# First attention in 64-row tiles with its turns shared out in another order, constants of later stages loaded earlier, and twelve places for gathered rows

## The chip, the cores and the metric

One core of a Trainium2 chip runs the whole program. It has five instruction queues: TensorE (PE, matrix products; PEld is its loading of weights), VectorE (DVE), ScalarE (ACT), GpSimd (POOL) and SyncE (SP), which only issues transfers. The metric is device time in microseconds; the median of three runs is quoted, and a profile is one execution with the hardware profiler on.

## The reference

Two transformer layers in float32 on x of 4 × 1024 × 128 = 4096 tokens:

```
kv, q = x @ Wkv, x @ Wq                    # 16 heads of 64, both rotated by position (rotary); q * 64 ** -0.5
local = layernorm(kv of the token's window of 128 and of the window before)
seg   = layernorm(sum over 16 tokens of softmax(kv @ Wproj) * kv)     # 32 segments in a sequence of 512
x = layernorm(x + softmax(masked q @ [seg, local].T) @ [seg, local] @ Wout + bout)
x = layernorm(x + x @ (ternary weight).T * scale)
x = layernorm(x + attention(x; 16 heads of 8, rotary) @ Wo + bo)
x = layernorm(x + expert chosen by the largest gate(rmsnorm(x)), times its score)
```

Keys and values of the first attention are the same rows, and a query sees 64 segment columns (those of the sequence and padding) and 2 × 128 window columns: 320 in all, called KEYS.

## The kernel before, in words

The program runs in stages, one after the other, with hand-written queues: each engine has its own list of instructions, and the order in that list is the order of execution; a semaphore wait stands in the queue and holds back all that is behind it.

*First attention* (`layer0_attention`), to about 1291 us: 32 tiles of 128 tokens. A tile t has eight turns p, one for each pair of heads. In a turn TensorE writes the scores of two heads into one of two banks `ps_s`: a mask through `identb` (L347), four matmuls with the transposed keys `KT` (L351), two with the segment keys `KG` (L360), each head on all 128 rows of the array with the query in `qT`, 64 rows of it multiplied by a cosine and 64 by a sine table. VectorE takes the maxima (L765), ScalarE the exponentials with their sums (L476), VectorE the reciprocals (L770), GpSimd scales the probabilities (`norm`, L594, behind a tiny instruction on `spare`, L554, that carries a wait), TensorE transposes them (`turn`, L374), ScalarE copies them (L484), and TensorE multiplies them with segment values and values (`values`, L388, L393). Scores of turn p stand in TensorE's queue ahead of the values of turn p − 2 and the transposes of turn p − 1.

Beside its own turns, tile t prepares tile n = t + 1: the `kv` products (L279); the rotation on VectorE (`rotate`, L663 to L665) and GpSimd's sum of its two halves (`add_halves`, L564); the query as 16 matmuls of 128 columns with weights `wqs` that hold each head twice (L289), and VectorE's product with the table `csT` (L669), in four quads; `stats` (L676) and `variance` (L682 to L686) of the layernorm; GpSimd's `deviation` (L65, L67); `normalise` (L692, L694); GpSimd's `gain` (L586); `add_bias` (L704); the softmax of the segments (`weigh` L570, `logits` L709, `seg_shift` L715 and L716, `seg_probs` L722 to L724, `seg_weights` L729), their sums (`seg_sums`), `seg_variance` (L735 to L741), `seg_deviation`, `seg_keys` (L745 to L751), their transpose (`seg_turn`, L327) and `copy_segments` (L760). Keys are transposed two heads at a time (`keys_turn`, L321) and copied by ScalarE (L505) into a ring of three windows. The output projection of the tile before (`out_proj`, L334) and the `residual` (L774) end a tile. kv, q, the segments' small products and the output projection all use the one bank `ps_r`.

*Between the attentions* (`between_attentions`), to about 1440 us: layernorm, ternary product, layernorm, q, k and v of the second attention. *Second attention* (`layer1_attention`), to about 2240 us: scores by pairs of matmuls on 62 or 64 rows (L1377, L1394). *Routing* (`route_and_scatter`), to about 2360 us: output projection with its bias added by a matmul from one row (L1765), layernorm, gate, and the rows scattered to memory in the order of their experts. *Experts* (`run_experts`), from about 2363 to 2532 us: 39 slots of 128 gathered rows; GpSimd issues each slot's gather (L2001) three slots ahead, into one of `XR` places, and waits for the store of the slot that had the place:

```
XR, ZR = 8, 4
if j >= XR:
    pool.wait_ge(y_out[(j - XR) % ZR], 16 * ((j - XR) // ZR + 1))
```

Each of these stages begins with the loads of its constants on SyncE's queue.

Of the kernel before, what the change touches and what calls it, by code (L numbers as in the profile page):

```python
# [32 lines left out]
RING = 3  # L33
# [36 lines left out]
def layer0_attention(nc, ctx, io, res, rows_dram):  # L70
# [5 lines left out]
    def sem(name):  # L76
# [5 lines left out]
    wqs = sb("wqs", [P, H0, P])  # L82
# [5 lines left out]
    csT = sb("csT", [P, N])  # L88
# [7 lines left out]
    qT = sb("qT", [P, 2, H0, P])  # L96
    KT = sb("KT", [P, H0, RING * P])
    KG = sb("KG", [P, H0, NSEG])
    V = sb("V", [P, 2, H0 * DH])
    gV = sb("gV", [P, 2, PAIRS, P])  # L100
    rc, rs = sb("rc", [P, H0, DH]), sb("rs_", [P, H0, DH])
    kvr = sb("kvr", [P, H0, DH])
    wl = sb("wl", [P, H0, DH])
    dif = sb("dif", [P, H0, DH])
# [25 lines left out]
    ps_r = ctx.enter_context(nc.psum_tensor("ps_r", [P, 512], F32))  # L130
    gk_dram = nc.dram_tensor("gk_dram", [H0, NSEG, DH], F32, kind="Internal").ap()
# [23 lines left out]
    q_done = sem("q_done")  # L155
# [5 lines left out]
    keys_ready = sem("keys_ready")  # L161
    kt_copied = sem("kt_copied")
# [15 lines left out]
    gv_landed = [sem(f"gv_landed{k}") for k in range(2)]  # L178
    var_done = sem("var_done")
    dev_done = sem("dev_done")  # L180
    gvar_done = sem("gvar_done")
# [7 lines left out]
    DVE_STEPS = 11  # L189
# [7 lines left out]
             (wqs[:, :, :], io["wqs"]), (csT[:, :], io["csT"])]  # L197
# [15 lines left out]
    def _(sp):  # L213
# [27 lines left out]
        sp.wait_ge(zeroed, 5)  # L241
# [6 lines left out]
        def two_tiles(i):  # L248
            for par in range(2):
                t = i * 2 + par  # L250
                n = t + 1

                sp.wait_ge(q_done, 4 * (t + 1))
# [10 lines left out]
        sp.wait_ge(cleared, 16 * TILES)  # L264
        for par in range(2):
            sp.wait_ge(x_landed[par], 16 * (TILES // 2 + 1))
# [4 lines left out]
    def _(pe):  # L271
        def kv(n, np_, half, turns=0):
            if half == 0:
                pe.wait_ge(x_landed[np_], 16 * (turns + 1))
                if not is_first(n):
                    pe.wait_ge(kg_copied, n)
            else:
                pe.wait_ge(rot_products, 2 * n + 1)
# [3 lines left out]
        def q(n, np_, quad):  # L282

            if quad == 0:
                pe.wait_ge(rot_products, 2 * n + 2)
            else:
                pe.wait_ge(q_done, 4 * n + quad)
            for k in range(4):
                mm = pe.matmul(ps_r[:, k * P:(k + 1) * P], wqs[:, 4 * quad + k, :], xT[:, np_, :],  # L289
                               start=True, stop=True)  # L290
            mm.then_inc(q_ready, 1)

        def logit_turn(n):
            pe.wait_ge(logit_done, n + 1)
            if not is_first(n) and not (isinstance(n, int) and n == 1):
                pe.wait_ge(res_done, n - 1)
            else:
                pe.wait_ge(q_done, 4 * n + 4)
            pe.transpose(ps_r[0:H0, 0:P], logit[:, :], ident[:, :]).then_inc(logit_turned, 1)

        def pk_turn(n):
            pe.wait_ge(pk_done, n + 1)
            pe.matmul(ps_r[:, 0:H0], pk[:, :], ident[0:H0, 0:H0], start=True, stop=True).then_inc(pk_turned, 1)
# [9 lines left out]
        def keys_turn(n, j):  # L313

            if j % 2 == 0:
                pe.wait_ge(vst_done, 2 * n + j // 2 + 1)
            if j or not is_first(n):
                pe.wait_ge(kt_copied, 16 * n + 4 * j)
# [4 lines left out]
            mm.then_inc(keys_ready, 1)  # L323

        def seg_turn(n):
            pe.wait_ge(gk_done, n + 1)
            pe.transpose(ps_r[:, 0:P], gk[:, :, :].rearrange("p a d -> p (a d)"), ident[:, :]).then_inc(gk_turned, 1)  # L327

        def out_proj(t, par):
            if not (isinstance(t, int) and t == TILES - 1):  # L330
                pe.wait_ge(q_done, 4 * t + 12)
# [5 lines left out]
        def scores(t, par, p, slots, w):  # L337
            if p % 2 == 0:
                pe.wait_ge(kt_copied, 16 * t + 4 + 2 * p)
            pe.wait_ge(q_done, 4 * (t + 1))  # L340

# [3 lines left out]
            for a in range(2):  # L345
                h = 2 * p + a
# [7 lines left out]
        def seg_scores(t, par, p):  # L354
            bank = ps_s[p % 2]
            if p == 0:
                pe.wait_ge(kg_copied, t + 1)
            for a in range(2):
                h = 2 * p + a
# [3 lines left out]
        def turn(t, p, keys=None):  # L363
# [3 lines left out]
            if p in (0, 1, 6, 7):  # L367
                pe.wait_ge(kt_copied, 16 * t + {0: 12, 1: 16, 6: 20, 7: 24}[p])
            if keys is not None:
                keys_turn(*keys)  # L370
# [6 lines left out]
        def values(t, par, p, turns):  # L377
# [6 lines left out]
            if p % 2 == 0 and (p or not is_first(t)):  # L384
# [3 lines left out]
            pe.matmul(ps_o[:, at:at + P], gV[:, par, p, :], pT[:, 4 * P:5 * P], start=True, stop=False,  # L388
                      skip_group_check=True)
            for s in range(2):  # L390
                for a in range(2):
                    h = 2 * p + a
                    mm = pe.matmul(ps_o[DH * a:DH * a + DH, at:at + P], V[:, (par + 1 + s) % 2, h * DH:(h + 1) * DH],  # L393
# [5 lines left out]

        kv(0, 0, 0)  # L400
        kv(0, 0, 1)
        for quad in range(4):
            q(0, 0, quad)
        logit_turn(0)
        pk_turn(0)
        seg_sums(0)
        keys_turn(0, 0)
        keys_turn(0, 1)
        seg_turn(0)
        pe.wait_ge(zeroed, 8)  # L410
        pe.wait_ge(late, ALL_LATE)

        def two_tiles(i):
            for par in range(2):
                t = i * 2 + par
                n, np_ = t + 1, 1 - par
                slots = (t + RING - 1) % RING, t % RING
                for p in range(PAIRS):
                    if p == 5:
                        logit_turn(n)  # L420
                    scores(t, par, p, slots, t % WIN)
                    if p:
                        seg_scores(t, par, p)
                    if p == 1:
                        kv(n, np_, 1)
                    elif p == 2:
                        q(n, np_, 1)
                    elif p == 3:
                        q(n, np_, 3)
                    elif p == 6:  # L430
                        pk_turn(n)
# [4 lines left out]
                    if p == 0 and not is_first(t):  # L436
                        seg_turn(t)
                    if p == 0 and is_first(t):
                        keys_turn(t, 2)
                    elif p == 0:  # L440
                        turn(t - 1, PAIRS - 1, (t, 2))
                    else:
                        turn(t, p - 1, {1: (t, 3), 6: (n, 0), 7: (n, 1)}.get(p))
                    if p == 0:
                        seg_scores(t, par, p)
                    if p == 0:
                        kv(n, np_, 0, i + par)
                    elif p == 1:
                        q(n, np_, 0)
                    elif p == 2:  # L450
                        q(n, np_, 2)
                    elif p == 3 and not is_first(t):
                        out_proj(t - 1, np_)
                    elif p == 6:
                        seg_sums(n)

# [3 lines left out]
        seg_turn(TILES)  # L460
        last = TILES - 1
        values(last, 1, PAIRS - 2, None)
        turn(last, PAIRS - 1)
        values(last, 1, PAIRS - 1, None)
        pe.wait_ge(kg_copied, TILES + 1)
# [3 lines left out]
    def _(act):  # L469
# [29 lines left out]
        def copy_keys(n, slot, j):  # L499


            act.wait_ge(keys_ready, 4 * n + j + 1)
            for a in range(2):
                for to in range(2):
                    act.activation(KT[DH * to:DH * to + DH, 4 * j + a:4 * j + 4:2, bass.ds(slot * P, P)],  # L505
                                   ps_k[DH * a:DH * a + DH, :].rearrange("p (k t) -> p k t", k=2), ACT.Copy
                                   ).then_inc(kt_copied, 1)


        act.wait_ge(zeroed, 8)  # L510
        seg_exp(0)
        copy_keys(0, 0, 0)
        copy_keys(0, 0, 1)

        def two_tiles(i):
            for par in range(2):
                t = i * 2 + par
                n = t + 1
                for p in range(PAIRS):
                    if p == 5:  # L520
                        seg_exp(n)
                    exps(t, p)
# [8 lines left out]
                    if p < 2:  # L531
                        copy_keys(t, t % RING, 2 + p)
                    elif p >= 6:
                        copy_keys(n, n % RING, p - 6)

# [7 lines left out]
    def _(pool):  # L543
        for n, fill in enumerate((KT[:, :, :], KG[:, :, :], V[:, :, :], gV[:, :, :, :], st[:, :, :])):
            pool.memset(fill, 0.0).then_inc(zeroed, 1)
        pool.wait_ge(zeroed, 5)
# [18 lines left out]

        def weigh(n):
# [6 lines left out]
        def deviation(n):  # L573
            pool.wait_ge(var_done, n + 1)
            pool_rsqrt(pool, row(sm, 7), row(sm, 5), eps[:, :], power[:, :], eps_added, 2 * n + 1).then_inc(dev_done, 1)

        def seg_deviation(n):
            pool.wait_ge(gvar_done, n + 1)
            pool_rsqrt(pool, gsm[:, 1:2], gmv[:, 1:2], eps[:, 0:1], power[:, 0:1], eps_added, 2 * n + 2).then_inc(gdev_done, 1)

        def gain(n, half):
            pool.wait_ge(cen_done, n + 1)
# [26 lines left out]
        add_halves(0, 1)  # L609
        deviation(0)  # L610
        weigh(0)
# [1635 lines left out]
```

## Time and profile before

| what | us |
|---|---|
| median of 3 runs (2536.19 to 2538.01) | 2537.79 |
| the profiled execution | 2534.41 |
| its span | 2532.6 |
| PE busy | 2162.4 (85%) |
| DVE busy | 1745.0 (69%) |
| ACT busy | 1274.4 (50%) |
| POOL busy | 1049.8 (41%) |

The span runs from the first instruction to the last. Busy time of an engine over the whole span mixes stages: PE stands at nine tenths and more in nearly all slices of both attentions, and at 4 to 7 tenths in the second stage, the routing and the experts. The mean granted clock of TensorE is 0.934 of full speed. A time is quoted as `start us, us`: the row's first instruction, and the length of the row.

### The profile page before, as it was taken

To read this page: it belongs to the slowest core of one execution; us is meant where nothing else is said; L and a number is where in the kernel's file an instruction comes from. 1 tells how busy PE (TensorE), PEld (TensorE's weight loads), DVE (VectorE), ACT (ScalarE), POOL (GpSimd) and SP (SyncE) were. 2 spreads that over 40 slices of the span, in tenths; PEclk is the share of its full clock that TensorE was granted. 3 is DMA by queue.
4 is the path that set the end of the run, shared out by engine and by line. 5 is a ranking of instruction groups with operands and counts; after the bars stand their busy time and mean duration, and the time that the engine had idled before them with its cause. 6 is when DMAs were issued, how large, how long until landed. Compare 5 with 4: busy or idle time off the path is not lost. (4 is left out here: it accounts for less than half of the span.)

```text
span 2532.6 us, 49965 instructions
## 1 busy us (share of the span) xinstructions
PE 2162.4 (85%) x15162; PEld 1450.3 (57%) x15162; DVE 1745.0 (69%) x4280; ACT 1274.4 (50%) x2668; POOL 1049.8 (41%) x1574
## 2 busy tenths in 40 slices
PE   3999999999999999999956489999999999976575
PEld 2787877877877777878733243333333333335343
DVE  3666666666766666666647589999989999724454
ACT  1555555555555565555521016676666667730232
POOL 3766756666666666666633300000000000014565
PEclk9999999999999999999967659999999999975799
DMA  3011110110110110110111331121121120021111
GB/s 120 24 46 36 31 45 27 41 45 23 44 45 23 44 45 22 45 45 22 45 48 66 84 50 18 20 34 19 24 29 19 24 29 2 2 116 46 55 49 34
DMA packets 102920, 100.43 MB, mean 40 GB/s; under 512 B 48309, under 2 KB 89144, under 8 KB 102176
## 3 DMA queue, kind: packets, MB, share of 16 engines
q1 hardware_dynamic: 98160, 87.60, 13.9%
q0 software_dynamic: 4656, 11.49, 1.5%
q8 instruction: 59, 0.97, 0.2%
q14 instruction: 45, 0.37, 0.1%
HBM read 48.53 MB, written 50.46 MB: 39 GB/s over the span
## 5 line engine op out<-in xcount | busy, mean ns | idle before, releaser
L1489 DVE TENSOR_REDUCE cmax<-ps_q 128x1 f32<-128x512 f32 x1024 | 640.3, 682 | 71.2 <-PE ps_q L1377 70.8
L1341 ACT ACTIVATE pT<-ps_t 128x1024 f32<-128x1024 f32 x512 | 495.9, 1023 | 291.1 <-PE ps_t L1394 291.0
L476 ACT ACTIVATE pr<-ps_s,nmax 128x320 f32<-128x320 f32 x512 | 265.5, 523 | 415.5 <-DVE nmax L765 414.1
L1377 PE MATMUL ps_q<-ka,qa 62*128 62x512 f32 x1024 | 396.9, 494 | 53.9 <-DMA ka<-parts_dram 27.1
L1377 PEld LDWEIGHTS ps_q<-ka,qa 62*128 62x128 f32 x1024 | 165.2, 191 | 390.7 <-DVE cmax L1489 328.8
L594 POOL TENSOR_SCALAR pr<-pr,prec 128x320 f32<-128x320 f32 x512 | 316.1, 629 | 0.0
L1314 POOL COPY vg<-v 128x36 f32<-128x36 f32 (+1 forms) x128 | 20.8, 221 | 695.4 <-PE ps_o L1405 695.1
L351 PE MATMUL ps_s<-KT,qT 128*128 (+1 forms) x2048 | 307.9, 277 | 0.0
L351 PEld LDWEIGHTS ps_s<-KT,qT 128*128 128x128 f32 x2048 | 283.1, 192 | 19.4 <-issue 13.0
L554 POOL TENSOR_TENSOR spare<-spare 128x1 f32<-128x1 f32 x321 | 104.9, 327 | 417.2 <-DVE prec L770 414.8
L1405 PE MATMUL ps_o<-pT,vg 128*32 128x512 f32 x2048 | 274.1, 607 | 0.5 <-ACT pT L1341 0.3
L765 DVE TENSOR_REDUCE nmax<-ps_s 128x2 f32<-128x640 f32 x256 | 209.3, 817 | 67.4 <-PE ps_s L360 66.9
L1394 PE MATMUL ps_t<-qa,ka 64*128 64x512 f32 x1024 | 241.6, 417 | 8.4 <-DMA qa<-mT 6.0
L374 PE MATMUL ps_xg<-ident,pr 128*128 128x128 f32 x1280 | 191.3, 281 | 23.6 <-POOL pr L594 23.5
L505 ACT ACTIVATE KT<-ps_xg 64x256 f32 (+1 forms) x520 | 195.9, 377 | 19.3 <-PE ps_xg L321 9.9
L484 ACT ACTIVATE prT<-ps_xg 128x640 f32<-128x640 f32 x256 | 179.9, 703 | 41.7 <-PE ps_xg L374 39.4
L374 PEld LDWEIGHTS ps_xg<-ident,pr 128*128 128x128 f32 x1280 | 142.8, 142 | 48.0 <-POOL pr L594 28.8
L393 PE MATMUL ps_o<-prT,V 128*64 128x128 f32 x2048 | 168.8, 286 | 0.0
L347 PE MATMUL ps_s<-masks,identb 128*128 (+1 forms) x512 | 154.5, 302 | 0.0
L289 PE MATMUL ps_r<-xT,wqs 128*128 128x128 f32 x1056 | 147.1, 283 | 4.2 <-DVE qT L669 2.4
L360 PE MATMUL ps_s<-KG,qT 128*128 128x64 f32 x1024 | 146.1, 266 | 0.1
L1394 PEld LDWEIGHTS ps_t<-qa,ka 64*128 64x128 f32 x1024 | 126.7, 187 | 32.6 <-ACT pT L1341 25.2
(246 smaller groups left out, 3418.3 us busy)
## 6 DMA issues: line engine op xcount, KB each, us to landing
rows_dram<-blank SPq DMA_DIRECT2D x32, 1032.0 KB, 5.7
gV<-gk_dram SPq DMA_DIRECT2D x66, 128.0 KB, 2.9
parts_dram<-part SPq DMA_DIRECT2D x16, 512.0 KB, 3.1
qa<-parts_dram SPq DMA_DIRECT2D x128, 64.0 KB
ka<-parts_dram SPq DMA_DIRECT2D x128, 64.0 KB
w<-in_w SPq DMA_DIRECT2D x2, 2048.0 KB, 10.5
xT<-in_xT SPq DMA_DIRECT2D x34, 64.0 KB, 4.8
b<-in_b SPq DMA_DIRECT2D x1, 2048.0 KB, 17.2
```

Of the source, the lines that this page charges most:

```text
L351: pe.matmul(bank[:, a, at:at + P], qT[:, par, h, :], KT[:, h, bass.ds(slot * P, P)], start=False, stop=False)
L374: mm = pe.transpose(ps_xg[:, k * P:(k + 1) * P], r[:, at:at + P], ident[:, :])
L476: e = act.activation(pr[:, p % 2, a * KEYS:(a + 1) * KEYS], ps_s[p % 2][:, a, 0:KEYS], ACT.Exp, bias=nmax[:, p % 2, a:a + 1], scale=1.0, a ...
L484: act.activation(prT[:, p % 2, :], ps_xg[:, 0:5 * P], ACT.Copy).then_inc(p_copied, 1)
L505: act.activation(KT[DH * to:DH * to + DH, 4 * j + a:4 * j + 4:2, bass.ds(slot * P, P)], ps_k[DH * a:DH * a + DH, :].rearrange("p (k t) -> ...
L594: s = pool.tensor_scalar(r, r, prec[:, p % 2, a:a + 1], 1.0, ALU.mult, ALU.mult)
L765: dve.tensor_reduce(nmax[:, p % 2, :], ps_s[p % 2][:, :, 0:KEYS], AX.X, ALU.max, negate=True).then_inc(max_done, 1)
L1341: act.activation(pT[:, step % 2, 2 * k:2 * k + 2, :], ps_t[k][:, :, :], ACT.Exp, scale=SCALE1).then_inc(t_exp, 1)
L1377: pe.matmul(ps_q[bank(s, (kind, c))][:, :], qa[r, hg, a // 2, k * P:(k + 1) * P], ka[r, hg, a // 2, h * 512:(h + 1) * 512], start=True, st ...
L1394: mm = pe.matmul(ps_t[k][:, a, :], ka[r, hg, k, kb * P:(kb + 1) * P], qa[r, hg, k, h * HALF:(h + 1) * HALF], start=True, stop=True)
L1405: mm = pe.matmul(ps_o[32 * a:32 * a + 32, :], vg[:, hg % 2, kb, a, :], pT[:, step % 2, a, :], start=(kb == 0), stop=(kb == KB - 1), skip_g ...
L1489: dve.tensor_reduce(cmax[:, a, k, h:h + 1], ps_q[bank(s, (kind, c))][:, :], AX.X, ALU.max, negate=True).then_inc(unit_read, 1)
```

## The change

*First attention, arithmetic.* The query is now made like the keys: two matmuls of 512 columns with `wq`, a rotation on VectorE (`rotate_query`, two halves of three instructions), a sum on GpSimd (`add_query`), transposes two heads at a time (`query_turn`) and a copy by ScalarE with the scale. Queries and keys stand as pairs, one head in rows 0 to 63 and the other in rows 64 to 127 of `qT` and `KT`; the segment keys stand in the same tile beside two windows, so a head's scores are one matmul of 320 columns on 64 rows. One ScalarE copy a turn takes the transposed pair of pairs; the segment values' matmul is written as two of 64 columns.

```diff
-                for k, slot in enumerate(slots):
-                    at = LOCAL[a] + k * P
-                    pe.matmul(bank[:, a, at:at + P], qT[:, par, h, :], KT[:, h, bass.ds(slot * P, P)],
-                              start=False, stop=False)
...
-                mm = pe.matmul(bank[:, a, GLOB[a]:GLOB[a] + NSEG], qT[:, par, h, :], KG[:, h, :], start=False, stop=True)
...
+                rows = slice(DH * a, DH * a + DH)
+                at = (KLOC, 0)[a]
...
+                mm = pe.matmul(bank[:, a, 0:KEYS], qT[rows, par, p, :], KT[rows, p, at:at + KEYS],
+                               start=False, stop=True)
...
-            pe.matmul(ps_o[:, at:at + P], gV[:, par, p, :], pT[:, 4 * P:5 * P], start=True, stop=False,
-                      skip_group_check=True)
+            for a in range(2):
+                pe.matmul(ps_o[DH * a:DH * a + DH, at:at + P], gV[:, par, p, a * DH:(a + 1) * DH], pT[:, 4 * P:5 * P],
+                          start=True, stop=False, skip_group_check=True)
...
-        def q_mult(n, np_, w, quad):
-            dve.wait_ge(q_ready, 4 * n + quad + 1)
-            dve.tensor_tensor(qT[:, np_, 4 * quad:4 * quad + 4, :], ps_r[:, :].rearrange("p (h t) -> p h t", h=4),
-                              csT[:, bass.ds(w * P, P)].unsqueeze(1).to_broadcast([P, 4, P]),
...
+        def rotate_query(n, w, half):
+            dve.wait_ge(q_ready, 2 * n + half + 1)
...
+            dve.tensor_tensor(rcq[:, hs, :], r, c, ALU.mult)
+            dve.tensor_tensor(rsq[:, hs, 0:h], r[:, :, h:DH], s0, ALU.mult)
+            dve.tensor_tensor(rsq[:, hs, h:DH], r[:, :, 0:h], s1, ALU.mult).then_inc(q_products, 1)
...
+        def add_query(n, half):
+            pool.wait_ge(q_products, 2 * n + half + 1)
...
+            pool.tensor_tensor(qr[:, hs, :], rcq[:, hs, :], rsq[:, hs, :], ALU.add).then_inc(qr_done, 1)
...
+        def copy_turn(t, p, own, other):
+
+            act.wait_ge(turn_ready, 8 * t + p + TURNS + 1)
...
+            act.activation(dst, ps_k.rearrange("p (k t) -> p k t", k=2), ACT.Copy, scale=scale).then_inc(turn_copied, 1)
```

*First attention, order.* The jobs for the next tile are dealt to the turns anew. VectorE: rotate in turns 0 and 1, rotate_query after the reciprocals of 0 and 4, stats in 1 and 2, variance in 2 (before: 3), residual and logits in 3, normalise in two halves in 5 (before: whole, in 4), add_bias in 6 and 7. The epsilon is added by VectorE, so GpSimd's deviation is one instruction. GpSimd: add_halves in turns 0 and 1, weigh in 1, add_query in 2 and 5, deviation in 3, gain in 5 and 6, seg_deviation in 6 (before: 7). TensorE: the output projection at the end of turn 2 (before: 3).

TensorE's queue before, one turn with query work (tile 0, turn 2); ps_s is the scores' bank, ps_r the shared bank, ps_xg the bank of transposes, ps_o that of the outputs:

```order
L347 MATMUL ps_s<-masks,identb 128x320
L351 MATMUL ps_s<-KT,qT 128x128 x2
L347 MATMUL ps_s<-masks,identb 128x320
L351 MATMUL ps_s<-KT,qT 128x128 x2
L360 MATMUL ps_s<-KG,qT 128x64 x2
L289 MATMUL ps_r<-xT,wqs 128x128 x4
L388 MATMUL ps_o<-prT,gV 128x128
L393 MATMUL ps_o<-prT,V 64x128 x4
L374 MATMUL ps_xg<-ident,pr 128x128 x5
L289 MATMUL ps_r<-xT,wqs 128x128 x4
```

And after, a turn with query work (tile 0, turn 4):

```order
L366 MATMUL ps_s<-masks,identb 128x320 x2
L375 MATMUL ps_s<-KT,qT 128x320 x2
L405 MATMUL ps_o<-prT,gV 64x128 x2
L410 MATMUL ps_o<-prT,V 64x128 x4
L304 MATMUL ps_r<-ident,logit 16x128
L331 MATMUL ps_xg<-ident,qr 128x128 x2
L390 MATMUL ps_xg<-ident,pr 128x128 x5
L295 MATMUL ps_r<-wq,xT 128x512
```

The two masks stand together ahead of two wide matmuls on 64 rows, and the query stands once, at the turn's end, with a transposing pair beside the probabilities.

VectorE's queue before, around turn 4 of a tile (nmax the maxima, prec the reciprocals, dif and cen the normalising, smax and e the segments' softmax):

```order
L765 TENSOR_REDUCE nmax<-ps_s 128x2
L709 TENSOR_REDUCE logit<-wl 128x16
L770 RECIPROCAL prec<-psums 128x2
L692 TENSOR_TENSOR dif<-kvr,sm 128x1024
L694 TENSOR_TENSOR cen<-dif,sm 128x1024
L715 TENSOR_REDUCE smax<-ps_r 16x8
L716 TENSOR_TENSOR e<-ps_r,smax 16x128
L765 TENSOR_REDUCE nmax<-ps_s 128x2
```

And after, around turns 5 and 6:

```order
L796 TENSOR_REDUCE nmax<-ps_s 128x2
L759 TENSOR_TENSOR wg<-ps_r,segsel 128x128
L801 RECIPROCAL prec<-psums 128x2
L722 TENSOR_TENSOR dif<-kvr,sm 128x512
L724 TENSOR_TENSOR cen<-dif,sm 128x512
L722 TENSOR_TENSOR dif<-kvr,sm 128x512
L724 TENSOR_TENSOR cen<-dif,sm 128x512
L796 TENSOR_REDUCE nmax<-ps_s 128x2
L734 TENSOR_TENSOR vst<-vn,lb 128x512
L801 RECIPROCAL prec<-psums 128x2
```

Normalise stands one turn later, in halves, and the first add_bias stands a turn later, ahead of the reciprocals.

GpSimd's queue before, from the deviation on (spare and pr are the norm, sm the deviation, vn the gain):

```order
L65 TENSOR_TENSOR sm<-sm,eps 128x16
L67 TENSOR_TENSOR sm<-sm,power 128x16
L554 TENSOR_TENSOR spare<-spare 128x1
L594 TENSOR_SCALAR pr<-pr,prec 128x320 x2
L586 TENSOR_TENSOR vn<-cen,lg 128x512
L554 TENSOR_TENSOR spare<-spare 128x1
L594 TENSOR_SCALAR pr<-pr,prec 128x320 x2
L586 TENSOR_TENSOR vn<-cen,lg 128x512
```

And after, from the norm of turn 5 on (qr the query's sum, gsm the segments' deviation):

```order
L564 TENSOR_TENSOR spare<-spare 128x1
L611 TENSOR_SCALAR pr<-pr,prec 128x320 x2
L603 TENSOR_TENSOR vn<-cen,lg 128x512
L581 TENSOR_TENSOR qr<-rcq,rsq 128x512
L564 TENSOR_TENSOR spare<-spare 128x1
L611 TENSOR_SCALAR pr<-pr,prec 128x320 x2
L68 TENSOR_TENSOR gsm<-gmv,eps 128x1
L70 TENSOR_TENSOR gsm<-gsm,power 128x1
L603 TENSOR_TENSOR vn<-cen,lg 128x512
```

The query's sum stands between the first gain and the norm of turn 6, and the segments' deviation ahead of the second gain.

*Later stages.* A class `Constants` holds tiles, their loads and a semaphore; the constants of the second stage are loaded during the first attention, those of the routing during the second attention. The bias bo is added to x2 by GpSimd in the second attention, after its first values, in place of the matmuls from one row. The gathered rows get twelve places.

```diff
+        for dst, src in mid.loads:
+            sp.dma_start(dst, src).then_inc(mid.landed, 16)
         sp.wait_ge(blank_set, 1)
...
         place(-1, 0)
+        for dst, src in tail.loads:
+            sp.dma_start(dst, src).then_inc(tail.landed, 16)
...
         values(0, 0)
+        pool.wait_ge(tail.landed, 16 * len(tail.loads))
+        for g in range(4):
+            pool.tensor_tensor(x2[:, 8 * g:8 * g + 8, :], x2[:, 8 * g:8 * g + 8, :],
+                               tail.tiles["bo"][:, :].unsqueeze(1).to_broadcast([P, 8, D]), ALU.add)
...
-                for b in range(2):
-                    pe.matmul(ps_p[:, b * 512:b * 512 + 512], ones[0:1, :],
-                              bo[0:1, :].unsqueeze(1).to_broadcast([1, 4, D]), start=True, stop=False,
-                              skip_group_check=True)
...
-        XR, ZR = 8, 4
+        XR, XS, ZR = 12, 8, 4
```

## Rows read from the trace of the kernel before

**Rows 1.** One line of the code (the residual): what released it, times, first to last start

```profile
L774 DVEq FUSED_REGOPS  x30: 75/84/100, 151.3 to 1262.3; - x30
```

**Rows 2.** Windows: length, busy us of PE, PEld, DVE, ACT, POOL, granted clock, DMA

```profile
1207.33:1245.32 37.99, 35.30 (x305) 30.16 (x305) 25.53 (x70) 21.20 (x61) 25.10 (x37) 1.00 0.13 37
323.50:327.00 3.50, 3.50 (x13) 2.28 (x12) 1.10 (x3) 0.82 (x3) 0.00 (x0) 0.52 0.21 47
```

**Rows 3.** Timeline of PE, one turn: start us, us, engine, line, operation, tiles

```profile
1218.29 0.30 PE L347 MATMUL ps_s<-masks,identb 128*128 x1
1218.42 0.61 PE L351 MATMUL ps_s<-KT,qT 128*128 x4
...
1219.45 0.56 PE L360 MATMUL ps_s<-KG,qT 128*128 128x64 f32 x4
1219.84 1.11 PE L289 MATMUL ps_r<-xT,wqs 128*128 128x128 f32 x8
1220.79 0.39 PE L388 MATMUL ps_o<-prT,gV 128*128 128x128 f32 x2
...
1221.69 0.77 PE L374 MATMUL ps_xg<-ident,pr 128*128 128x128 f32 x5
1222.29 1.95 PE L334 MATMUL ps_r<-wout,oT 128*128 128x128 f32 x16
```

**Rows 4.** Timeline of PE, a tile's end; idle time before and its releaser in brackets

```profile
1243.56 0.33 PE L327 MATMUL ps_r<-ident,gk 128*128 128x128 f32 x1 [1.43 <-DVE gk L751]
```

**Rows 5.** Timeline of PE in the second attention

```profile
1847.69 0.40 PE L1394 MATMUL ps_t<-qa,ka 64*128 64x512 f32 x2
1847.93 0.39 PE L1377 MATMUL ps_q<-ka,qa 62*128 62x512 f32 x1
```

**Rows 6.** Timeline of DVE in one tile

```profile
1208.40 0.69 DVE L663 TENSOR_TENSOR rc<-ps_r,cosn 128x512 f32<-128x512 f32 x1 [0.25 <-PE ps_r L279]
...
1209.67 0.16 DVE L770 RECIPROCAL prec<-psums 128x2 f32<-128x2 f32 x1
...
1227.94 1.22 DVE L692 TENSOR_TENSOR dif<-kvr,sm 128x1024 f32<-128x1024 f32 x1
1229.20 1.24 DVE L694 TENSOR_TENSOR cen<-dif,sm 128x1024 f32<-128x1024 f32 x1
...
1240.17 0.17 DVE L770 RECIPROCAL prec<-psums 128x2 f32<-128x2 f32 x1 [1.20 <-ACT pr L476]
```

**Rows 7.** Timeline of POOL in the same tile

```profile
1222.36 0.21 POOL L554 TENSOR_TENSOR spare<-spare 128x1 f32<-128x1 f32 x1 [0.52 <-DVE prec L770]
1222.55 1.05 POOL L594 TENSOR_SCALAR pr<-pr,prec 128x320 f32<-128x320 f32 x2
...
1228.10 1.11 POOL L554 TENSOR_TENSOR spare<-spare 128x1 f32<-128x1 f32 x1 [1.19 <-DVE prec L770]
1229.19 2.08 POOL L594 TENSOR_SCALAR pr<-pr,prec 128x320 f32<-128x320 f32 x2
1231.23 1.27 POOL L586 TENSOR_TENSOR vn<-cen,lg 128x512 f32<-128x512 f32 x1
```

**Rows 8.** Timeline of PE, its first instruction

```profile
13.27 1.22 PE L279 MATMUL ps_r<-wkv,xT 128*128 128x512 f32 x1 [13.27 <-DMA csT<-in_csT]
```

**Rows 9.** Timeline of DVE, the start of the second stage

```profile
1298.83 0.28 DVE L1068 TENSOR_REDUCE ws<-w 128x1 f32<-128x128 f32 x1 [7.58 <-DMA w<-in_w]
```

**Rows 10.** The page's slices, POOL and TensorE's clock, tenths in 40 slices

```profile
POOL 3766756666666666666633300000000000014565
PEclk9999999999999999999967659999999999975799
```

**Rows 11.** Timeline of PE, the start of the routing

```profile
2246.91 1.97 PE L1761 MATMUL ps_i<-ident_d,inter 128*128 128x128 f32 x8 [6.95 <-DMA rowid<-in_rowid]
2248.81 3.78 PE L1765 MATMUL ps_p<-bo,ones_d 1*128 1x512 f32 x4
```

**Rows 12.** Waits in the experts' stage: waiter, releaser, us in total, times, longest

```profile
POOL xg L2001 <- DMA out<-yo,xg: 32.5, 30, 1.9
```

More of the change, by code:

```diff
@@ L264, in _ @@
         sp.wait_ge(cleared, 16 * TILES)
+        sp.wait_ge(mid.landed, 16 * len(mid.loads))
         for par in range(2):
@@ L777, in _ @@
         dve.wait_ge(consts, ALL_CONSTS)
-        dve.wait_ge(zeroed, 8)
+        dve.wait_ge(zeroed, 7)
         own = Tally(dve, dve_step, 0)
         rotate(0, 0, 0)
+        rotate_query(0, 0, 0)
         rotate(0, 0, 1)
-        for quad in range(4):
-            q_mult(0, 0, 0, quad)
         stats(0, 0)
@@ L788, in _ @@
         seg_shift(0, own)
-        normalise(0, own)
+        rotate_query(0, 0, 1)
+        normalise(0, 0, own)
+        normalise(0, 1, own)
         seg_probs(0, own)
@@ L806, in two_tiles @@
                 for p in range(PAIRS):
-                    if p == 0 and not is_first(t):
-                        copy_segments(t, t % WIN)
-                    elif p == 4 and not is_first(t):
-                        residual(t - 1)
+                    maxima(t, p)
+                    if p == 0:
+                        rotate(n, w, 0)
+                    elif p == 1:
+                        rotate(n, w, 1)
+                    elif p == 2:
+                        mark = own.done(stats(n, 1))
+                    elif p == 4:
+                        seg_shift(n, own)
@@ L828, in two_tiles @@
                     recips(t, p)
-                    if p == 1:
-                        q_mult(n, np_, w, 0)
+                    if p == 0:
+                        rotate_query(n, w, 0)
+                    elif p == 1:
                         stats(n, 0)
                     elif p == 2:
-                        q_mult(n, np_, w, 2)
-                        mark = own.done(stats(n, 1))
+                        variance(n, own, mark)
                     elif p == 3:
-                        variance(n, own, mark)
+                        if not is_first(t):
+                            residual(t - 1)
+                        logits(n)
@@ L837, in two_tiles @@
                     elif p == 4:
-                        normalise(n, own)
+                        rotate_query(n, w, 1)
+                        seg_probs(n, own)
                     elif p == 5:
-                        add_bias(n, 0)
+                        normalise(n, 0, own)
+                        normalise(n, 1, own)
                     elif p == 6:
+                        seg_variance(n, own)
+                    elif p == 7:
+                        copy_segments(n, n % WIN)
                         add_bias(n, 1)
-                    elif p == 7:
-                        seg_keys(n, own)
@@ L2148, in output_and_experts, with __init__, load @@
             part(step)
+class Constants:
+    def __init__(self, nc, ctx, name, shapes):
+        self.tiles = {k: ctx.enter_context(nc.sbuf_tensor(f"{k}_{name}", shape, F32)) for k, shape in shapes.items()}
+        self.landed = ctx.enter_context(nc.semaphore(f"{name}_landed"))
+        self.loads = []
+    def load(self, key, src):
+        dst = self.tiles[key]
+        self.loads.append((dst[:, :, :] if key == "wqk" else dst[:, :], src))
 def build(nc, io, out):
+    SLOTS = TILES + E - 1
     with ExitStack() as ctx:
@@ L2188, in _tables @@
         before = np.full((P, P), -1e30 if w == 0 else 0)
-        slots = [before, own]
+        slots = [own, before] if w % 2 == 0 else [before, own]
         segs = np.where(w * P + q > SEG * np.arange(NSEG)[None] + SEG - 1, 0, -1e30)
```

402 lines of the change are left out of this document (196 added, 206 removed).

## The prediction

> **What bounds the kernel now.** I read the windows and the line of the clock first, then the period of the first attention, then TensorE's timeline in one tile, then VectorE's and GpSimd's beside it, and last the waits at the stage borders.
>
> The first attention (A) runs to about 1291 us, half the span; its period is the pitch of the residual's releases, (1262.3 − 151.3)/29 = 38.31 us a tile [rows 1]. In a tile without a disturbance TensorE is busy 35.30 of 37.99 us, VectorE 25.53, GpSimd 25.10 [rows 2]: TensorE bounds it, and the others wait for it. The reader is to see in its timeline how one turn is filled [rows 3]: masks .13, the scores of a head pair 1.55 from the first mask to the next work (1218.29 to 1219.84), a quad of q .95 (1219.84 to 1220.79), values .90 (1220.79 to 1221.69), five turns of probabilities .60 (1221.69 to 1222.29). At the tile's end it waits 1.43 us for the segment keys [rows 4].
>
> **The change part by part.**
>
> *Scores.* Today a turn has two masks (.27), four 128-column matmuls and two of 64 columns (.39 from 1219.45 to 1219.84), so the four take 1.55 − .27 − .39 = .89, or .45 for the 256 columns of a head. The new form streams 320 columns a head from 64 rows: .45 × 320/256 = .56. Two matmuls on the two halves of the rows start 4 ns or so apart in the second attention and take .24 together (1847.69 to 1847.93) [rows 5], so I let the two heads run beside each other: .27 + .56 + .1 = .93 a turn, .62 less, 5.0 us a tile. Bounds: not beside each other gives 1.39 (1.3 us less a tile).
>
> *Query.* Four quads of .95 go (3.8); two matmuls of the same 512 columns come (1.9) and eight transposes, whose pitch by the five of [rows 3] is .12 (1.0): 0.9 less. The values' segment matmul becomes two of 64 columns: +.1 to .2 a tile. TensorE loses about 5.7 us a tile: if that were all of it, 37.99 − 5.7 = 32.3.
>
> One more change of tile shape comes into each turn (64 rows for the scores, then 64 columns for the values). The record of a mask lasts .30 and the next work starts .13 after it, so .17 overlaps; a full stop there would cost .17 × 8 = 1.4 us a tile of TensorE's time, below what is free by then.
> The Trainium skill, TensorEngine Tiling (Array Packing), section Key Properties, says that changing the tiling mode drains TensorE, while different tiles load and multiply in parallel; the second half agrees with the 4 ns of [rows 5], the first speaks against the change and would give the 1.4 us above.
>
> *VectorE* becomes the floor. Its 25.53 us a tile gain about .6 (two query rotations of three instructions, pitch 1.27 as 1208.40 to 1209.67 [rows 6], for four products of q; one small addition in the variance). Between maxima and reciprocals it idles 1.20 behind the exponentials when it has no job there (at 1240.17) [rows 6]; the new order has a full job there in turns 0, 1, 2 and 7, none in 3, and short ones in 4 to 6, so about 1.2 + .7 + .9 + .5 = 3.3 stays idle. With small gaps, 30.0 us a tile, for TensorE now has less (28 to 29).
>
> *Waits on TensorE in the new order.* The q of the first half stands at the end of turn 0, behind scores .93, kv .95, values .90 and turns .60 + .25; rotate_query is reached some 1.2 us before it. The second kv shares its one bank with that q (wait .5); the first statistics wait for GpSimd's add (.6); the residual for the output projection, now one turn earlier (.7); the second q (.45); the segment keys' turn at the tile's end (.5, as today's 1.43 [rows 4] shortened by the earlier deviation). Sum 4.0: 34.0 us a tile.
>
> *VectorE and GpSimd stopping each other.* The small instruction ahead of a norm takes .21 and the norm 1.05 alone; beside the normalising of 1.22 and 1.24 they take 1.11 and 2.08 [rows 6, 7]. The new order has normalise in two halves (four instructions) against norm(5), variance against weigh, norm(2) and add_query, add_bias(0) and seg_keys against gain, add_query and seg_deviation. A GpSimd addition of 512 columns is 1.27 [rows 7], so one hit costs up to that. Not one: 34.0. At the three places where the order makes it likely (normalise, add_bias(0), seg_keys), .9 each: 36.7. Everywhere: 38.4, and with 1.2 more for stretches at the lower clock, 39.6. I take the middle of 34.0 and 39.6, 36.8, since rows 6 and 7 show the loss and not which engine is first in the new order. Of 38.31 that is −1.5 us × 32 tiles = −48 (bounds −138 and +41).
> The Trainium skill, SBUF — State Buffer, section SBUF: two separate sides, calls the port pair of VectorE and GpSimd an exclusive lock that one of them holds for a whole instruction while the other fully blocks; [rows 7] agrees (1.11 for .21). By it alone every meeting counts, which is the rival of 39.6 below.
>
> *Prologue.* TensorE starts at 13.27, waiting for the last constants [rows 8]; the table csT and half of the query weights are gone, and the four quads in a row become two matmuls between the kv ones: −6 (0 to −10).
>
> *Second stage.* Its first VectorE work waits 7.58 us for w [rows 9], which now lands during A: 0 to −7.6, as GpSimd's fills there may be next: −4. The SyncE loads stand ahead of A's loop, whose DMA share is .13 [rows 2]: nothing. The four additions of bo on GpSimd in the second attention: nothing, since GpSimd's slices stand at 0 there [rows 10]; without that cover 4 × 2.5 us, each as two additions of 512 columns [rows 7].
>
> *Routing.* TensorE waits 6.95 us for rowid [rows 11]; now only the fills are ahead: −5 (0 to −6.95). The four pairs of bias matmuls go; the first takes 3.78 at the lower clock [rows 11]. As the projection also waits for the copy of the turned rows, I take 2.3 each of 0 to 3.8: −9. Together −14 (0 to −22).
>
> *Experts.* GpSimd waits 32.5 us in 30 gathers for the place's store of eight slots before, 1.9 at the most [rows 12]; twelve slots back has landed four slots of 169/39 = 4.3 us earlier (the stage from 2363 to 2532), so all of it goes, and GpSimd's own work, the matmuls and the chain of a slot are next: −25 of the 32.5 (0 to −32.5).
>
> *Sum.* Against the profiled execution of 2534.4 (span 2532.6): −48 − 6 − 4 − 14 − 25 = −97, so 2437. The median of the runs shown is 2537.8, 3.4 above it: 2441.
>
> **The rivals.**
>
> 1. *The engines hardly meet.* A goes to 34.0 a tile: 32 × 2.8 more, about 2351. For it: TensorE's 5.7 us and a VectorE floor of 30.0; against it: rows 6 and 7, where one meeting already cost about 2 us of GpSimd.
> 2. *The lock in full.* 39.6 a tile: +41 in A, the rest as above: 2441 + 90 = 2531, within .3% of before. For it: [rows 7]; against: two meetings of one pair overlap, and a norm has a turn of slack. The page on SBUF speaks for this one.
> 3. *Slower: TensorE's clock.* In the stretch of 323.50 to 327.00, TensorE works without a gap and is granted .52, the lower of its two levels (1.2 GHz) [rows 2]; what the engine did before was a wait at the tile's end. In the slices of the second stage and of the routing, where it has gaps all the time, the clock is at 5 to 7 tenths [rows 10]. The new A leaves TensorE idle a fifth of the time, before 7%. If the clock fell in most tiles for most of a tile, its 28.5 us would become up to 57; each stretch of 3.5 us at the lower level costs 1.7 when TensorE is the one waited for. The other terms give 49, so it decides from 38.31 + 49/32 = 39.8 us a tile; at 41 it would be 2441 + 32 × 4.2 = 2575. Against: in the second attention and the experts it stays at 9 in most slices.
> 4. *The two heads don't run beside each other.* 1.39 instead of .93 a turn: +3.7 us of TensorE a tile, of which VectorE's floor hides half, +2: 2505. Against: [rows 5], though those are narrow forms of one pass.
> 5. *The places aren't what GpSimd lacks.* E keeps its 25: 2466. It stays inside the first forecast's own range.
>
> **How the numbers follow.** Forecast (A between 35.2 and 38.2, fifth rival included) 2390 to 2490, chance .46; first rival .24; second .13; third .09; fourth .08. The range that leaves out the outer fifth: 2340 to 2535, which reaches to a full gain of A with 33.6 a tile and just short of before. A measurement of this kernel can tell .2% (5 us) from no change. The third rival is slower in .07 and near before in .02; the second, spread ±20 about 2531, gives .02 within and .01 slower; the rest is faster: .88 faster, .04 same, .08 slower.
>
> **What would show it.** Period of the residual at 36.8 (34 to 39.6); scores of a turn at .9 to 1.0 from mask to values, the two heads' matmuls starting together (fourth rival: 1.4); norm(5) and the small instruction ahead of it lengthened beside normalise; the clock of A at .95 or more (third rival: below .8); no wait for w, rowid or out ahead of a gather. The forecast is wrong in kind if TensorE stays busy over 90% of a tile or VectorE idles over 8 us in it.

## The result, and the profile after

The changed kernel takes 2503.4 us (four runs, 2500.7 to 2504.0) against 2537.7: a ratio of 0.9865, 95% interval 0.985 to 0.9879. It is faster by 34 us (1.3%), where 97 were forecast, and lies inside the range of 2340 to 2535.

By the borders of the stages in the two profiled executions (end of VectorE's last instruction of each), whose spans are 30.5 us apart, every stage gains but the one that was rewritten:

| stage | before, us | after, us | difference | forecast |
|---|---|---|---|---|
| first attention, with its prologue | 1291.3 | 1305.2 | +13.9 | −54 |
| between the attentions | 143.6 | 142.3 | −1.3 | −4 |
| second attention | 805.7 | 805.0 | −0.7 | 0 |
| routing | 116.4 | 100.8 | −15.6 | −14 |
| experts | 175.6 | 148.8 | −26.8 | −25 |

The period of the first attention answers to [rows 1]; the line is again the residual's, from its releases, first to last start:

```profile
L805 DVEq FUSED_REGOPS  x30: 69/81/100, 145.3 to 1278.4; - x30
```

(1278.4 − 145.3)/29 = 39.07 us a tile, .76 more than before; the first release comes 6.0 us earlier. The prologue itself gives 8.3, as the first maxima of all start at 51.1 us where they started at 59.5. Where the time of a tile goes is in the windows (length, busy us of PE, PEld, DVE, ACT and POOL, granted clock, DMA), for one whole tile from turn 3 to turn 3, its turns 5 to 7, and the start of turn 0 of the next:

```profile
1198.90:1237.99 39.09, 31.40 (x225) 18.38 (x225) 28.82 (x75) 17.46 (x53) 25.45 (x38) 0.91 0.12 36
1207.33:1219.90 12.57, 7.91 (x67) 4.86 (x67) 10.43 (x20) 6.46 (x20) 8.59 (x11) 0.96 0.00 0
1219.90:1225.10 5.20, 4.98 (x15) 1.89 (x17) 2.27 (x6) 1.21 (x5) 2.39 (x5) 0.50 0.30 74
```

Against [rows 2], TensorE is busy 3.9 us less in a tile and VectorE 3.3 us more, though only .6 of new instructions were forecast for it. TensorE has gaps in turns 5 to 7, and then works almost without a gap in turn 0 at half its clock. Its timeline over that border, and the same work two turns later:

```profile
1219.93 0.48 PE L349 MATMUL ps_r<-ident,gk 128*128 128x128 f32 x1 [2.32 <-DVE gk L781]
1220.59 0.71 PE L366 MATMUL ps_s<-masks,identb 128*128 x2 [0.19 <-issue]
1221.23 1.44 PE L375 MATMUL ps_s<-KT,qT 64*128 64x320 f32 x4
1222.60 2.07 PE L287 MATMUL ps_r<-wkv,xT 128*128 128x512 f32 x2
...
1231.96 0.43 PE L366 MATMUL ps_s<-masks,identb 128*128 x2
1232.32 0.81 PE L375 MATMUL ps_s<-KT,qT 64*128 64x320 f32 x4
1233.20 0.44 PE L405 MATMUL ps_o<-prT,gV 128*64 128x128 f32 x4
```

The wait at the tile's end has grown from 1.43 [rows 4] to 2.32 us, and behind it the scores take 1.44 where they take .81 in turn 2. In this profile the clock stands at .92 from 200 to 1200 us; taken tile by tile it is .87 to .96, so it falls in every one.

The second reading is VectorE's timeline beside GpSimd's, of the same tile:

```profile
1210.66 0.93 DVE L722 TENSOR_TENSOR dif<-kvr,sm 128x512 f32<-128x512 f32 x1
1211.62 0.90 DVE L724 TENSOR_TENSOR cen<-dif,sm 128x512 f32<-128x512 f32 x1
...
1213.79 1.63 DVE L734 TENSOR_TENSOR vst<-vn,lb 128x512 f32<-128x512 f32 x1 [0.53 <-POOL vn L603]
...
1217.88 1.25 DVE L775 TENSOR_SCALAR g<-g,gmv,gsm 128x64 f32<-128x64 f32 x1 [0.20 <-POOL gsm L70]
...
1235.57 1.30 DVE L710 TENSOR_TENSOR sm<-st 128x16 f32<-128x16 f32 x1
```

```profile
1211.96 1.70 POOL L603 TENSOR_TENSOR vn<-cen,lg 128x512 f32<-128x512 f32 x1
1213.62 1.26 POOL L581 TENSOR_TENSOR qr<-rcq,rsq 128x512 f32<-128x512 f32 x1
1215.58 0.19 POOL L564 TENSOR_TENSOR spare<-spare 128x1 f32<-128x1 f32 x1 [0.71 <-DVE prec L801]
...
1217.81 1.26 POOL L603 TENSOR_TENSOR vn<-cen,lg 128x512 f32<-128x512 f32 x1
...
1234.46 2.36 POOL L587 TENSOR_TENSOR wl<-kvr,wproj 128x1024 f32<-128x1024 f32 x1
```

The last three VectorE instructions each start inside one of GpSimd's (the query's sum, the second gain, weigh) and end .05 to .54 us behind it: 1213.62 + 1.26 = 1214.88 and 1215.42; 1219.07 and 1219.13; 1236.82 and 1236.87. Where they meet no GpSimd instruction they take .69 and .31 (below) and .18 (the kernel before, 1222.23), so I read .94, .94 and 1.12 as waits that the profile counts as busy. GpSimd was not late itself: behind the query's sum it waited .71 for VectorE's reciprocals (1215.58). The first two rows are the second half of normalise, beside the norm of turn 5; the first half took .69 and .71. The first gain, behind that norm, took 1.70 for 1.26.

In the later stages the waits are gone as forecast. VectorE at the start of the second stage, and TensorE at the start of the routing (answering to [rows 9, 11]):

```profile
1311.31 0.29 DVE L1083 TENSOR_REDUCE ws<-w_mid 128x1 f32<-128x128 f32 x1 [6.08 <-POOL eps_b L992]
```

```profile
2253.25 1.97 PE L1770 MATMUL ps_i<-ident_tail,inter 128*128 128x128 f32 x8 [1.34 <-POOL nowhere L1702]
```

Both now wait for GpSimd, which fills constant tiles (eps_b, nowhere). In the second stage this wait is only 1.5 us shorter than the one for w, in the routing 5.6 shorter than the one for rowid.

### The profile page after: what moved, and what is told of

Its sections match the earlier page's. It is cut to its first block and busy times, and to the rows that moved or that the text cites. A ratio compares the mean times of both kernels' runs of the same rounds, so it can differ in the third digit from the quotient of the medians.

```text
span 2502.1 us, 43809 instructions
## 1 busy us (share of the span) xinstructions
PE 2032.1 (81%) x12944; PEld 1087.1 (43%) x12944; DVE 1861.7 (74%) x4445; ACT 1152.6 (46%) x2407; POOL 1109.9 (44%) x1610
## 5 line engine op out<-in xcount | busy, mean ns | idle before, releaser
L611 POOL TENSOR_SCALAR pr<-pr,prec 128x320 f32<-128x320 f32 x512 | 297.4, 594 | 0.0
L564 POOL TENSOR_TENSOR spare<-spare 128x1 f32<-128x1 f32 x321 | 90.0, 280 | 385.4 <-DVE prec L801 385.4
L796 DVE TENSOR_REDUCE nmax<-ps_s 128x2 f32<-128x640 f32 x256 | 208.6, 815 | 31.5 <-PE ps_s L375 31.4
L375 PE MATMUL ps_s<-KT,qT 64*128 64x320 f32 x1024 | 223.6, 514 | 5.4 <-DVE KT L791 5.3
L405 PE MATMUL ps_o<-prT,gV 128*64 128x128 f32 x1024 | 118.5, 311 | 74.3 <-ACT prT L491 41.2
L390 PEld LDWEIGHTS ps_xg<-ident,pr 128*128 128x128 f32 x1280 | 149.8, 144 | 38.0 <-POOL pr L611 37.6
L405 PEld LDWEIGHTS ps_o<-prT,gV 128*64 128x64 f32 x1024 | 53.3, 142 | 237.5 <-issue 97.5
L410 PEld LDWEIGHTS ps_o<-prT,V 128*64 128x64 f32 x2048 | 129.6, 145 | 0.0
L287 PE MATMUL ps_r<-wkv,xT 128*128 128x512 f32 x132 | 105.9, 895 | 25.8 <-DVE rsq L699 14.9
L366 PE MATMUL ps_s<-masks,identb 128*128 (+1 forms) x512 | 116.5, 311 | 3.3 <-issue 3.0
```

What stands on the lines that cost most here:

```text
L375: mm = pe.matmul(bank[:, a, 0:KEYS], qT[rows, par, p, :], KT[rows, p, at:at + KEYS], start=False, stop=True)
L390: mm = pe.transpose(ps_xg[:, k * P:(k + 1) * P], r[:, at:at + P], ident[:, :])
L410: mm = pe.matmul(ps_o[DH * a:DH * a + DH, at:at + P], V[:, s, h * DH:(h + 1) * DH], pT[:, (2 * a + s) * P:(2 * a + s + 1) * P], start=Fals ...
L611: s = pool.tensor_scalar(r, r, prec[:, p % 2, a:a + 1], 1.0, ALU.mult, ALU.mult)
L796: dve.tensor_reduce(nmax[:, p % 2, :], ps_s[p % 2][:, :, 0:KEYS], AX.X, ALU.max, negate=True).then_inc(max_done, 1)
```

## The experiments

Theories for the 39.07 us: the *clock* (TensorE's lower level in turn 0) and the *lock* (VectorE's instructions standing behind GpSimd's). A tile's period below is from each run's own residual line, as above; each ratio is to runs of the kernel before that were made beside it (medians 2533.3 to 2537.7). Where a turn's length is given, it runs from its maxima to the next turn's, as the mean over 26 tiles.

| run | time, us | ratio to before, 95% interval | period, us | clock, 200 to 1200 us |
|---|---|---|---|---|
| the change | 2503.4 | 0.985 to 0.9879 | 39.07 | .92 |
| e2_addq | 2462.1 | 0.9681 to 0.9713 | 37.85 | .95 |
| e5_fill | 2458.6 | 0.9679 to 0.9717 | 37.47 | .98 |
| e10_weigh | 2438.3 | 0.961 to 0.9646 | 37.00 | .96 |
| e6_fill_addq | 2425.0 | 0.9544 to 0.9579 | 36.28 | 1.00 |
| e7_order | 2405.5 | 0.9465 to 0.9503 | 35.87 | .98 |
| e8_order_fill | 2400.5 | 0.9451 to 0.9483 | 35.67 | 1.00 |
| e9_order_fill8 | 2377.8 | 0.937 to 0.9402 | 35.02 | .99 |
| e3_late | 2488.7 | 0.9795 to 0.9828 | 38.28 | .99 |
| e4_eight | 2530.9 | 0.9961 to 0.9981 | 38.95 | .92 |

**The later stages alone (e3_late).** The first attention of before, with the loads of the second stage's constants on its SyncE queue, and all the rest of the change.

> The first attention of before with everything else of the change: constants of the later stages ahead of time, bo added by GpSimd, twelve places. By the borders of the stages in the two traces (the second stage -1.3, the second attention -.7, routing -15.6, experts -26.8) it takes 44 us less than before, 2493 us, faster than the whole change; then the new first attention alone costs time (+10 to +14). Rival: the later stages gain only since the first attention hands over otherwise; then it stands at 2503 or above.

2488.7 us: 48 less than before, where the borders say 44, and 15 less than the whole change. The later parts give their gain without the new first attention, and the new first attention costs time.

**Eight places (e4_eight).**

```diff
-        XR, XS, ZR = 12, 8, 4
+        XR, XS, ZR = 8, 8, 4
```

> The changed kernel with eight places for gathered rows. If the wait for a place's store is what the twelve take away, the experts' stage is 26.8 us longer again, 2530 us (rival: the shorter stage comes from the earlier constants, and eight places cost under 5 us, 2507).

2530.9 us, 27.5 more. GpSimd's wait in the experts' stage (us in total, times, longest) is back as in [rows 12], and in the changed kernel there is no such row:

```profile
POOL xg L2004 <- DMA out<-yo,xg: 31.4, 30, 1.9
```

The stage takes 175.2 us against 148.8, so of 31.4 us of waiting 26.4 were its length.

**The second sum of the query in the next tile (e2_addq).** One instruction moves in GpSimd's queue, with the wait of rotate_query taken for each half apart.

```diff
                     elif p == 5:
                         gain(n, 0)
-                        add_query(n, 1)
...
                     if p == 0:
+                        if not is_first(t):
+                            add_query(t, 1)
                         add_halves(n, 0)
...
-                dve.wait_ge(qr_done, 2 * n)
+                dve.wait_ge(qr_done, 2 * n - 1 + half)
```

> The changed kernel with the second sum of the query (GpSimd, 1.26) moved from turn 5 to turn 0 of the next tile, ahead of add_halves; nothing else. Theory of the lock: the first add_bias of turn 6 takes .69 instead of 1.63, and a tile falls by .9, to 38.2, the kernel to 2474 us. Theory of the clock: the .9 only lengthens the waits behind it in turn 7, the clock still falls in each tile, and a tile falls by .4 at most, to 2490 us.

2462.1 us; 1.22 us less a tile, more than either theory said. The add_bias is free, its 1.63 being .69:

```profile
1215.44 0.69 DVE L735 TENSOR_TENSOR vst<-vn,lb 128x512 f32<-128x512 f32 x1 [0.53 <-POOL vn L603]
```

The lock's .94 is there: turn 6 takes 3.54 us for 4.40. The rest lies in turns 7 and 0, which are .17 and .21 shorter, and the clock rises from .92 to .95; that the clock is the reason for this rest was not shown.

**A fill at the tile's end (e5_fill, e6_fill_addq).** Transposes whose output nobody reads stand ahead of the segment keys' turn, in TensorE's wait.

```diff
                     elif p == 7:
+                        pe.wait_ge(gm_done, n + 1)
+                        for _ in range(18):
+                            pe.transpose(ps_g, ident[:, :], ident[:, :])
                         seg_turn(n)
```

> The changed kernel with 18 transposes more a tile whose output nobody reads, ahead of the segment keys' turn at the tile's end, where TensorE waits 2.32 us (1.9 us of work). Theory of the clock: the lower clock of turn 0 in every tile (scores 1.44 for .81, kv 2.07 for 1.02, values .97 for .61) makes a tile 2.3 us longer; the clock of the first attention stays above .97 and a tile takes 36.8, the kernel about 2430 us. Rival of the lock: VectorE and GpSimd stopping each other sets the tile's length; the clock rises, and the tile falls by .3 at most, 2494 us.

2458.6 us, between the two theories: 1.60 us less a tile, by work that was added. TensorE's timeline at the end of a tile of this run:

```profile
1176.00 3.23 PE L466 MATMUL ps_r<-ident 128*128 128x128 f32 x18
1179.06 0.27 PE L349 MATMUL ps_r<-ident,gk 128*128 128x128 f32 x1
...
1180.00 0.81 PE L375 MATMUL ps_s<-KT,qT 64*128 64x320 f32 x4 [0.40 <-DVE KT L794]
1180.74 1.13 PE L287 MATMUL ps_r<-wkv,xT 128*128 128x512 f32 x2
```

In this tile the clock still falls, as in half of the tiles of this run, but in the fill (18 transposes in 3.06 us, at .12 each they would be 2.2), and it is back when the scores come: .81 for 1.44, and kv 1.13 for 2.07. VectorE's waits from 150 to 1240 us, first of the changed kernel, then of this run (us in total, times, longest):

```profile
DVE rcq L697 <- PE ps_r L295: 56.6, 56, 2.4
DVE rc L683 <- PE ps_r L287: 50.6, 56, 1.3
DVE nmax L796 <- PE ps_s L375: 26.4, 53, 1.0
DVE KT L791 <- PE ps_r L349: 15.1, 28, 0.6
```

```profile
DVE rcq L700 <- PE ps_r L295: 44.0, 59, 1.1
DVE KT L794 <- PE ps_r L349: 28.5, 29, 1.6
DVE rc L686 <- PE ps_r L287: 25.4, 58, 0.5
...
DVE nmax L799 <- PE ps_s L375: 12.2, 43, 0.3
```

The waits for the query, kv and scores fall from 133.6 to 81.6 us, over 28 and 29 tiles from 4.8 to 2.8 a tile; the one for the turned segment keys grows by .4. Turn 0 takes 5.06 us for 6.47. Turn 7, in which the fill stands, stays at 5.56, though its scores come sooner. The clock is shown as a cause; the fill wins 1.6 net of its own length, not the 2.3 that I read off the stretched rows.

> The same fill on top of the query's second sum moved to the next tile's first turn (2462 us without the fill, clock still falling in each tile). If clock and lock cost their own time each, a tile falls by another 2.0 to 2.3, 2390 to 2400 us; if the sum's move had already taken what the clock costs, under .5, 2450 or more.

2425.0 us, 36.28 a tile: the fill gives 1.57 on top of the moved sum, the sum 1.19 on top of the fill. That is less than the 2.0 to 2.3 expected, but as much as the fill gives alone (1.60): the two causes add up.

**The order (e10_weigh, e7_order).** e10 moves weigh behind the norm of turn 2 on top of e2; e7 also deals the segments' work anew.

```diff
                         add_halves(n, 1)
-                        weigh(n)
                     elif p == 2:
+                        weigh(n)
                         add_query(n, 0)
...
                     elif p == 5:
                         gain(n, 0)
+                        gain(n, 1)
                     elif p == 6:
                         seg_deviation(n)
-                        gain(n, 1)
```

and on VectorE in turn 6 seg_variance ahead of the reciprocals, add_bias(n, 0) behind them.

> The query's second sum moved (2462 us), and weigh behind the norm of turn 2; seg_variance and the gains stay where the change has them. It parts the two moves of the reordered kernel (2405 us, 2.05 us a tile less than with the sum's move alone). By the turns of that run, turn 2 gives .47 and turn 4 .21: .7 a tile, 2440 us, and the segments' half is then worth 1.35. Theory that each blocked instruction costs its whole length: 1.1 a tile, 2427 us.

> The query's second sum moved as before, weigh behind the norm of turn 2 (the first instruction of the variance then stands 1.1 us less behind it), seg_variance between maxima and reciprocals of turn 6 with add_bias behind them, both gains in turn 5 (seg_keys then meets no GpSimd instruction). No fill. Theory of the lock: 1.1 + 1.0 less a tile than with the sum's move alone, 2395 us, and the clock falls in fewer tiles, since TensorE waits less at the tile's end. Rival: what is freed is waited for again in turn 0 at the lower clock; under .6 a tile, 2443 us or more.

e10: 2438.3 us, .85 less a tile; e7: 2405.5, another 1.13, of which some .4 is in turn 0, as the clock stands at .98 for .96. The two instructions in e7 are back at their own length:

```profile
1173.04 0.19 DVE L711 TENSOR_TENSOR sm<-st 128x16 f32<-128x16 f32 x1
```

```profile
1158.42 0.31 DVE L776 TENSOR_SCALAR g<-g,gmv,gsm 128x64 f32<-128x64 f32 x1 [1.14 <-POOL gsm L70]
```

The first, the variance, gains less than its 1.1, for VectorE then waits for the scores of turn 3. They stand behind the output projection, which TensorE works at without a gap from 1172.30 to 1174.09 in the tile of this VectorE row of e7:

```profile
1175.31 0.82 DVE L797 TENSOR_REDUCE nmax<-ps_s 128x2 f32<-128x640 f32 x1 [0.87 <-PE ps_s L375]
```

**Order and fill (e8_order_fill, e9_order_fill8).** e8 has 18 transposes, e9 eight.

> That order and the fill together. If lock and clock add up, 39.07 - 1.2 - 2.1 - 2.2 = 33.6 us a tile, near the 34.0 that the prediction had for a tile without either, about 2330 us; if TensorE's own work (scores now 1.24 a turn, not .93) bounds first, 35 or more, 2375.

2400.5 us: the pieces do not add up, and not for the reason that I gave, TensorE's own work in the scores. In e7 the wait that the fill stands in is only 1.1 us, and 18 transposes outlast it: turn 7 takes 5.69 us, with eight 4.98.

> The reordered kernel (2405 us without fill, 2400 with 18 transposes a tile) with a fill of 8. With 18 the clock stays up, but turn 7 grows from 5.15 to 5.69 us, as the fill (2 us) outlasts the wait it stands in (1.1). If 8 keep the clock up too, a tile takes 35.66 - .55 = 35.1 and the kernel 2383 us; if the clock falls again in part of the tiles, turn 0 goes back from 5.05 towards 5.73 and the kernel takes 2397 or more.

2377.8 us, 35.02 a tile, the fastest of all: 6.1% below before (0.937 to 0.9402), and about 122 us below the change by the two ratios. Its residual line and its window of 200 to 1200 us, columns as above:

```profile
L809 DVEq FUSED_REGOPS  x30: 69/81/100, 137.8 to 1153.3; - x30
```

```profile
200.00:1200.00 1000.00, 870.85 (x6843) 544.83 (x6840) 723.08 (x2096) 489.84 (x1477) 760.81 (x1067) 0.99 0.14 41
```

The window reaches into the second stage; from 200 to 1175 us, inside the first attention, the clock is 1.00.

## Why the prediction was wrong, point by point

The range, the sign and the gains outside the first attention held. The size did not, and the sign held only through those gains: the first attention, forecast at −54, cost 13.9. The step that failed is the last of its sum, "I take the middle of 34.0 and 39.6, 36.8", which takes lock and lower clock together at half of their full price, 2.8 of 5.6. The period measured 39.07, which is 5.1 above 34.0.

- *Bounds, prologue, later stages.* Prologue −8.3 (forecast −6); routing −15.6 (−14); experts −26.8 (−25), with e4 showing the places as the cause; the added bo at no cost in the second attention. The second stage gave 1.3 of the 4 forecast: GpSimd's fills, which the text named as next, were next, and almost as late as w.
- *Scores.* The two heads do run together, but a turn's scores take 1.24 (1231.96 to 1233.20), not .93. The heads' first matmuls start 7 ns apart. Two things were not in the sum. A pass of 320 columns on 64 rows takes .37, against .28 by my scaling; and the change of tile shape costs, .23 from the second mask to the first 64-row matmul where the masks follow each other in .14, and the next weights are loaded only as the last such matmul ends (here .06 behind its end, where nothing else holds them .07 ahead of it). The Trainium skill, TensorEngine Tiling (Array Packing), section Key Properties, says that a change of tiling mode drains TensorE; the .23 agrees with it. That is 2.5 us more TensorE work a tile than forecast; TensorE still is busy only 31.40 of 39.09 us.
- *Waits on TensorE, 4.0.* Right in size at the full clock, though not term by term: in e5 the longest waits are 1.1 for the query (forecast 1.2) and .5 for kv (.5), while the residual (.7) waits for nothing. At the lower clock the longest are 2.4 and 1.3. VectorE idles 39.09 − 28.82 = 10.27 us in the tile, over the 8 that the prediction named as a sign of being wrong in kind; 4.8 of it are the waits for query, kv and scores, of which the fill took 2.0.
- *The lock, 2.7 at three places.* The mechanism was right and the size was not. By the rows of one tile: .94 at add_bias, .94 at seg_keys, .43 in normalise (.93 and .90 for .69 and .71), 1.12 in the variance that I had counted only at the upper end, and a wait of .53 for a gain that was itself held: 4.0. The runs moved the first, the second and the variance (1.22, 1.13 and .85 us a tile with what followed); normalise was moved in none. The reason given for the middle, that the rows don't show which engine is first, was a mistake: the order shows it. add_query stands right behind the gain whose end lets add_bias go, and gain(1) right behind the deviation that lets seg_keys go. GpSimd goes on at once (1213.62, 1217.81), and VectorE starts .17 and .07 us later (1213.79, 1217.88): it is second both times.
- *The clock, 1.2 at the upper end only.* A fill against it wins 1.6 a tile, and in the changed kernel it fell in every tile. The row on which I leaned, a fall in one tile of before after a wait at its end, was the right one; I did not carry it over to a tile in which the wait grows from 1.43 to 2.32 and the turns before it have gaps too.

34.0 + 4.0 + 1.6 = 39.6, against 39.07 measured, so it came out near my own upper end of 34.0 + 4.4 + 1.2. That the sum fits so well is in part luck: the 34.0 stands on a scores term that was 2.5 too small on a TensorE that was not the bound, and not every place of the lock was moved. Of the rivals the second, the lock in full with the lower clock, is what happened; it was given .13. The third came true in part: the clock fell in every tile, but for a part of it, mainly in turn 0. The Trainium skill, SBUF — State Buffer, section SBUF: two separate sides, says that the loser of the shared port pair fully blocks; the ends at 1214.88, 1219.07 and 1236.82, with VectorE's .05 to .54 behind them, agree, and here it is the rule by which the forecast should have gone.

What stays open: why turns 7 and 0 gained with e2's one moved instruction, so that it gave 1.22 and not .94; and how much of the remaining 35.0 us in e9 is the normalise of turn 5, whose second half still takes .93 and .90 beside GpSimd's norm.

## What to carry to other kernels

When work is moved off a saturated TensorE, read the two queues of VectorE and GpSimd against each other at each hand-over: in this kernel whatever stood in GpSimd's queue directly behind the instruction that released VectorE ran first, and a VectorE instruction with its tensors in SBUF then waited for its end. Put such a GpSimd instruction into a turn where VectorE works from PSUM. And a TensorE that is no longer saturated has a price of its own: if it waits right ahead of serial work, spend a little useless work in the wait (here 8 transposes a tile, .85 us a tile from e7 to e9), not so much that it outlasts the wait.

## What the runs showed of the hardware

- A tensor_scalar with one tensor and two per-partition scalars (g, 128x64) was held by a GpSimd addition just as an instruction with two tensors: 1.25 us against .31 alone. VectorE's reductions and statistics beside GpSimd work kept their length (maxima .81 at 1212.45 beside a gain, statistics 1.12 at 1234.42 beside weigh). So did a product from PSUM: in e9 the second of rotate_query takes .41 at 1106.22, inside the query's sum on GpSimd from 1105.62 to 1106.89.
- Added TensorE work made the kernel faster: 18 transposes a tile took 45 us off (2503.4 to 2458.6), as the lower clock fell in half of the tiles and there on them, and not on the scores.
- A pair of float32 matmuls on 64 rows ran on the two halves of the array together (starts 7 ns apart), as the pairs of [rows 5] do: four passes of 320 columns in .81 us of record, where one pass takes .37. Part of what that saves is given back at each change of tile shape (.23 for .14 into it).
